# A gated cross-attention and expert block: the register loop over pairs of steps written out

### What does this kernel compute?

```python
x = x + tanh(g_xattn[0]) * xattn(layernorm(x), ctx_1024, ctx_1024, wq, bq, wk, bk, wv, bv, wo, bo)
x = x + tanh(g_ffn[0]) * ffn(layernorm(x), gate_w, expert_w, expert_b, combine_w)

# xattn: heads of 16 channels; the scores are masked to the causal part of each
# block of 128 tokens and the window before it
attn = softmax(where(valid, q @ k.T, neg_inf)); out = (attn @ v) @ wo.T + bo
# ffn
probs = softmax(tokens @ gate_w.T); top2_w, top2_idx = top_k(probs, 2)
mixed = sum(silu(tokens @ expert_w[e].T + expert_b[e]) * top2_w for e in top2_idx)
out = mixed @ combine_w.T
```

### What was edited?

The loop over a register is replaced by the same steps with constant numbers, in all five engine programs.

```diff
         def run_steps(eng, step):
 
-            first = STAGES + 1 + (NPAIR - STAGES - 1) % 2
-            for i in range(1, first):
-                step(i, i)
-            with eng.Fori(first, NPAIR - 1, 2) as i:
-                step(i, first)
-                step(i + 1, first + 1)
-            for i in range(NPAIR, NPAIR + STAGES - 1):
+            for i in range(1, NPAIR + STAGES - 1):
                 step(i, i)
```

### What did one profiled run look like?

How to read it: one execution, slowest core, us unless ns; L and a number is a source line. 1 busy time by engine, 2 the same in 40 slices (tenths; PEclk the granted TensorE clock), 3 DMA queues, 4 the chain that set the end, 5 groups by cost and what they waited for, 6 DMA issues and landing times.

```text
span 1113.1 us, 34404 instructions
## 1 busy us (share of the span) xinstructions
PE 1015.6 (91%) x10558; PEld 836.6 (75%) x10558; DVE 865.8 (78%) x3538; ACT 893.4 (80%) x1648; POOL 579.5 (52%) x1029
## 2 busy tenths in 40 slices
PE   3666999999999999999999999999999999899976
PEld 3555888888778788787878788787878878788755
DVE  5645888888868787887878788787878878788864
ACT  2333988888879888788888888788888878888876
POOL 1356565566646555664656466455646645565310
PEclk8888999999989999999999999999999999999998
DMA  5555555544525555353455535345554534555000
GB/s 153 77 88 86 87 97 96 97 87 82 84 51 84 95 95 94 69 80 63 79 93 95 96 76 86 52 82 87 95 96 79 84 53 83 84 95 77 21 11 19
DMA packets 101500, 89.28 MB, mean 80 GB/s; under 512 B 15880, under 2 KB 101392, under 8 KB 101392
## 3 DMA queue, kind: packets, MB, share of 16 engines
q1 hardware_dynamic: 101392, 88.18, 46.8%
HBM read 28.89 MB, written 8.39 MB: 33 GB/s over the span
## 4 chain that ended last, share of the span: by engine, by line
PE 49%; DVE 15%; issue 11%; ACT 9%; DMA 8%; SPq 7%; POOL 1%; DVEq 1%; ACTq 0%; POOLq 0%
PE bank L501 16%; PE bank L443 6%; DMA QS<-q_part 6%; PE bank L434 6%; PE bank L489 5%; PE bank L457 5%; PE bank L425 5%; SPq L373 4%; DVE unused L1041 2%; DVE inv_sum L1050 2%; PE bank L473 2%; DVE mix L1069 2%; PE bank L558 2%; ACT L876 2%; ACT L879 2%
## 5 line engine op out<-in xcount | busy, mean ns | idle before, releaser
L1041 DVE CUSTOM_DVE_ANT_0 unused<-bank,cst 128x128 f32<-128x128 f32 x1024 | 227.9, 286 | 31.1 <-PE bank L457 28.3
L501 PE MATMUL bank<-ew_hi,x2T_hi 128*128 128x512 f32 x512 | 216.3, 422 | 3.5 <-DVE mix L1069 3.5
L501 PE MATMUL bank<-ew_hi,x2T_lo 128*128 128x512 f32 x512 | 206.9, 404 | 0.0
L501 PE MATMUL bank<-ew_lo,x2T_hi 128*128 128x512 f32 x512 | 206.8, 404 | 0.0
L1069 DVE SCALAR_TENSOR_TENSOR mix<-bank,w_tok,mix 128x256 f32<-128x256 f32 x448 | 186.5, 475 | 17.3 <-ACT bank L798 17.1
L1275 POOL TENSOR_SCALAR_AFFINE_SELECT w_nat<-w_nat 128x512 f32<-128x512 f32 x256 | 155.5, 639 | 80.6 <-ACT w_nat L781 80.5
L781 ACT ACTIVATE w_nat<-bank 128x512 f32<-128x512 f32 x256 | 139.4, 594 | 45.8 <-PE bank L473 43.4
L879 ACT ACT_TABLE_LOAD x128 | 164.2, 1283 | 2.3
L876 ACT ACT_TABLE_LOAD x128 | 164.2, 1283 | 2.2
L798 ACT ACTIVATE bank<-bank 128x512 f32<-128x512 f32 x256 | 147.2, 582 | 7.0 <-PE bank L501 6.7
L473 PE MATMUL bank<-QS,KS 98*128 98x128 bf16 x1024 | 84.2, 225 | 41.0 <-DVE mix L1069 27.2
(11 more groups left out here) (136 smaller groups left out, 2208.1 us busy)
## 6 DMA issues: line engine op xcount, KB each, us to landing
KS<-k_part SPq DMA_DIRECT2D x192, 128.0 KB, 4.6
QS<-q_part SPq DMA_DIRECT2D x192, 128.0 KB, 4.7
x_in<-in_x_dram SPq DMA_DIRECT2D x32, 256.0 KB, 5.4
c_in<-in_ctx_dram SPq DMA_DIRECT2D x32, 256.0 KB, 5.2
x_res<-in_x_dram SPq DMA_DIRECT2D x32, 256.0 KB, 5.2
out_dram<-y SPq DMA_DIRECT2D x32, 256.0 KB, 2.2
w_nat<-in_L_ffn_expert_w_dram SPq DMA_DIRECT2D x8, 256.0 KB, 4.4
QS<-max_row SPq DMA_DIRECT2D x128, 4.0 KB, 1.7
```

The costliest lines, as they stand in the source:

```text
L501: last = mm(bank[:, :], l, r, start=n == 0, stop=n == len(terms) - 1)
L1041: last = v.tensor_tensor_reduce(unused[:, u % 2, g, :], bank[:, g * P:(g + 1) * P], causal, -1.0, 3.4e38, ALU.add, ALU.min, accum_out=neg_ ...
```

### How long did it take before?

| | before |
|---|---|
| median of 3 runs | 1117.83 us (1116.33 to 1122.22) |
| profiled execution, its own time | 1114.84 us |
| span of its trace | 1113.1 us |
| mean granted TensorE clock | 0.961 |
| busy: PE, ACT, DVE, POOL | 1015.6, 893.4, 865.8, 579.5 us |
| instructions in the trace | 34404 |
| instruction queues q14 and q8 | 0.66 and 0.44 MB |
| chain that ended last: PE, DVE, issue, ACT | 49%, 15%, 11%, 9% |

### Faster or slower?

Faster: a run takes 3.9% less time than it did.

| | before | after |
|---|---|---|
| median | 1117.84 us (1116.33 to 1122.22, 4 runs) | 1075.28 us (1073.38 to 1075.78, 4 runs) |
| ratio | | 0.961, 95% interval 0.9581 to 0.9639 |
| profiled execution, its own time | 1114.84 us | 1075.78 us |
| span of its trace | 1113.1 us | 1074.0 us |
| mean granted TensorE clock | 0.961 | 0.973 |

The kernel is 42.6 us faster. The counts of matmuls, VectorE, ScalarE and GpSimd operations on data are the same; the 2925 instructions that are gone are register arithmetic, branches and the like. The instruction queues are the DMA queues whose packets the trace calls instruction (16 KB each on q8, 8 KB on q14), and they are read here as bringing the program. After the change q8 brought 1.39 of 2.00 MB, and TensorE has 21888 of the 31479 instructions, both 70%; so q8 is read here as TensorE's queue and q14 as that of the other engines.

A forecast was written before the change was run, and what follows sets the result against it. TensorE was taken to bound the steps, kept idle at the loop's turns. 1117.8 us less 38.3 for 11 turns gives 1079.5; with 1.5 for gaps of new code, 1081 us, range 1074 to 1098.

The forecast's parts named there:

- The place: Register loop's turn: VectorE's gap before a body, 11 times, 40.7 us in all, makes TensorE wait 27.2 us for the mix.
- 38.3 us for the turns: Steps 9 to 30: 682.5 us against 644.2 for 21 undisturbed steps; the 11 turns cost 3.5 us each.
- 1.5 us for gaps of new code: Whole kernel: 1.5 us added to 1079.5 us for gaps that the new code may bring.
- The rate of an undisturbed step: Steps 5 to 9: (304.4 - 181.7) / 4 = 30.68 us each, the loop's first pass among them.
- the clock's share included: Loop turns: the 38.3 us, 3.5 each, already contain the clock's share, given no size of its own.
- The way to the other side: Written-out steps: fetch falls behind, each of 24 steps pays a turn's 3.5 us, 1163 us; chance of slower 0.04.

### Why was the prediction right?

**The main cause.** The kernel lost its time at the turn of VectorE's loop: 41.2 of the 42.9 us won from step 9 to step 30 lay in the 11 steps with a turn. After its branch back VectorE stood for 4.0 to 4.7 us until its next instruction, 11 times, because the first instructions of its two-step body (353 in the trace) had to be fetched again: q14 brought 49 packets of program in 640 us of such turns. With VectorE's program alone written out and the other four loops kept, the kernel took 1075.7 us, the 1075.3 us of the full change; with VectorE's loop alone kept it took 1120.8. With all loops kept and VectorE's body cut to one step, which makes 23 turns of 0.3 us, it took 1078.3 us, and the instruction queues brought nothing in 640 us. With the two-step body kept and `hint_back_edge` set for VectorE's loop, which puts one instruction more at its head, it took 1083.8 us, with turns of 0.24 to 0.29 us and again nothing brought; so the length of the body alone does not make the turn dear. How that instruction acts on the branch was not shown.

**The place was named rightly.** The prediction read the chain of waits, in which VectorE's branch is followed by 4.66 us of issue time, and the 40.7 us that VectorE idled at 11 turns, and said that TensorE's 27.2 us of waiting for VectorE's mix hang on it. Both waits are gone after the change, and TensorE is busy for 62.84 us of a stretch of 63.50, up from 60.86. The prediction read the gap on VectorE, but did not part VectorE's turn from those of the other engines; the other four engines' turns took at most 0.35 us from the branch to the next instruction, and the kernel that kept only those turns lost nothing to them.

**The size.** Predicted were 1081 us, 38.3 us for the turns less 1.5 us for gaps of new code; measured were 1075.3, 42.6 us less than before. Two terms were off:

- The rate of an undisturbed step was taken as 30.68 us, from the starts of five steps. Two of the four intervals, 31.02 and 30.74 us, already touch the first pass of the loop; the others were 30.47 and 30.48. After the change a step takes 30.46 us. Over 21 steps the difference is 21 x 0.22 = 4.6 us, and 38.3 + 4.6 = 42.9 is what these steps gave.
- The 1.5 us for gaps of new code did not come. The queue q8 brought 1.39 MB in place of 0.44, as 24 steps of code are now fetched once, and the steps are no longer for it.

Together they are 6.1 us, and the forecast was 5.7 us too high.

**Of a turn's cost, part was the clock.** VectorE idled for about 3.7 us at a turn and TensorE for about 2.4, since it had work in hand for the first part; yet the step with the turn was longer by 3.7 us as a rule, not by 2.4. The rest is the TensorE clock. In the trace of before the granted clock falls to half about when TensorE resumes (0.8 us before to 1.5 us after), at ten of the 11 turns, for 6.8 us at the first and 3.4 us at the others. The one turn without a fall cost 32.99 - 30.54 = 2.45 us, about the 2.38 us that TensorE idled there; the usual one cost 34.25 - 30.54 = 3.7 us. Two windows of 10 us of before show it, at that turn and at the next (width, busy PE, PEld, DVE, ACT, POOL, granted clock, DMA):

```profile
505.00:515.00 10.00, 7.62 (x111) 5.83 (x110) 6.14 (x15) 7.80 (x14) 3.11 (x10) 1.00 0.56 76
569.00:579.00 10.00, 7.63 (x101) 5.62 (x100) 6.14 (x16) 7.14 (x14) 3.29 (x10) 0.83 0.53 67
```

TensorE is equally busy in both, but the trace has 111 matmuls in the one and 101 in the other, where the granted clock was 0.5 from 575.1 to 578.5 us and 1.0 in the rest. What a turn cost beyond TensorE's idle time was 1.1 to 1.4 us at nine falls and 2.6 us at the first, twice as long: some 14 of the 42.6 us, an estimate from these steps (41.2 us for the turns less the 27.2 us that TensorE waited). The prediction had this share inside its sum, "the clock's share included", because it took the turn's cost from whole steps, but did not say how large it was.

**The way to the other side did not open.** The prediction's strongest way to a slower kernel was fetching that falls behind in straight code, at 1163 us. The straight code ran without a gap of that kind: from 150 to 960 us of the trace after, no engine stood at "issue" for more than 0.8 us at a time, VectorE for no more than 0.2. What was costly was VectorE's branch back, with its program brought again: 4.0 to 4.7 us. The straight code took 30.46 us per step, with 56 packets on q8 and 48 on q14 in 640 us. With VectorE's body cut to one step, all five loops turned without any fetch in 640 us, and so they did with VectorE's 354 instructions in the trace once `hint_back_edge` was set.

### What carries over to other kernels?

Before writing out a loop, measure each engine's own turn: the time from its branch to its next instruction, and whether the instruction queues are idle while it loops. An engine whose turn takes 0.2 or 0.3 us can keep its loop, registers and all; the one that takes 4 us can be written out, be given a body half as long with twice the turns, or be given `hint_back_edge`, and the three gave 42, 39 and 34 us here. When the price of a stage is worked out from whole steps, take the undisturbed step from steps that neither end of the loop touches.

### What did the runs show that was not expected?

- Twice as many turns were faster: 23 turns with 179 instructions in the pass took 1078.3 us, 11 turns with 353 took 1117.3.
- TensorE's pass of 746 listed instructions, its matmuls not counted, is more than twice VectorE's and turned without a fetch: q8 moved no packet in the 640 us in which it looped.
- Register arithmetic for every wait and address cost nothing on four engines (30.48 against 30.46 us per step). VectorE's own loop with one step in its body cost (980.6 - 305.4) / 22 = 30.69 us per step, 0.23 more. The single steps of that trace take 30.50 to 30.55 us where VectorE alone turns and 30.82 to 30.88 us where the other engines turn too, so most of it lies in the steps where the turns fall together; why these cost more was not tried.
- At nine of the 11 turns an idle stretch of 2.3 to 3.1 us on TensorE came with 3.4 us at half clock, which cost 1.1 to 1.4 us more: half as much again.
